# Batch 0's normalised x formed by ScalarE, both low weight parts by GpSimd, one transpose per part of a batch, and new orders on all engines

## The chip, the cores and the metric

One core of a Trainium2 chip. The metric is the device time of one execution in microseconds. The engines are TensorE (PE; its weight loads are PEld), VectorE (DVE), ScalarE (ACT), GpSimd (POOL) and the queue engine SyncE (SP), which issues every DMA of this kernel.

## What is computed

One pre-norm block on x of 4 batches, 512 tokens and 256 features. First attention with a linear kernel, then a gated feed-forward with ternary weights:

```
y   = layernorm(x)
Q,K = relu(y Wq' + bq) * decay, relu(y Wk' + bk) * decay ;  V = y Wv' + bv       # 16 heads of 16
out = (Q (K'V)) / (Q . sum_n K + 1e-6)
x   = x + out Wo' + bo
y2  = layernorm(x)
wu, wg, wd = ternary(W_up), ternary(W_gate), ternary(W_down)     # scale = mean|W|, round to -1, 0, 1
x   = x + (silu(y2 wu') * (y2 wg')) wd'
```

## The kernel before

There is one program per engine, and each is a list of calls written out by hand at the end of the engine's block; every call waits on semaphores for what it reads and for the buffers that it overwrites. So the order on each engine is fixed, and a call that waits holds up all that stands behind it on its engine. Most products are made in two parts, a high part (rounded by ACT) and a low part (value minus high part, by POOL or DVE), and TensorE multiplies hi by hi, hi by lo and lo by hi.

A batch goes through these stages. Attention: `norm1_stats` and `norm1_var` (DVE), `rstd_and_shift` (POOL, L405 to L409), k and q from x directly (`project_k`, `project_q` for batches 0 and 1, `project_kq` for 2 and 3, with the weight centred by `mean_of_weight` on PE, L1197, and `centre_weight` on DVE, L835), the bias (`bias_k`, `bias_q`, `bias_kq`), `sum_k`, the product of k and y (`high_kx`, `low_kx`), `sum_kv`, `mask_kv`, `turn_qz`, `fold_wo`, `attend`, `add_attention`. Batch 0's y is made by DVE in `norm1_first` (L824), the other batches' by ACT in `norm1` (L551). Feed-forward: `norm2` gives y2; batch 0's y2 is turned by PE (`turn_y2`, L1190); that of batches 1 to 3 is cast by ACT (`high_of_y2`, L618) and DVE (`low_of_y2`, L949) in two halves of 256 tokens, and each half of each part is turned by a transposing DMA that SP issues (L367): four a batch. For each of 8 slices e of the hidden width PE runs `up` and `gate` (four products of 512 columns each, two with the high and two with the low part of y2, L1370 and L1375), ACT `silu_of_up` and `high_of_hidden`, DVE `hidden` (L960), POOL `low_of_hidden`, and PE `down` (eight products of 256 columns). `up` or `gate` of slice e waits for `hidden` of slice e-2. One batch's feed-forward is interleaved with the next batch's attention in the PE list, so that PE has work while the other engines prepare.

Beside real work PE runs `keep_warm` products on zeros (L1433): 8 at the start, 6 behind the products of k, then 4, 3, 1 and 6. The first weight's low part is made by DVE (L842), the second by POOL (L420). The product of a pair of token tiles in batch 0, before:

```
mm(ps, xT_hi[:, d, tok], w_hi[:, d, c], ...)      # hi and lo alternate, behind a wait for w_lo
mm(ps, xT_hi[:, d, tok], w_lo[:, d, c], ...)
```

The transposing DMAs of one batch, before, in SP's queue, with the store of the batch before behind them:

```
for n, ready in enumerate((s_y2_hi, s_y2_lo)):
    for j in range(2):
        sp.wait_ge(ready, b * 2 + j + 1)
        sp.dma_start_transpose(y2T[(b + 1) % 2][n][:, part(j, T)], y2_part[n][:, part(j, SEQ)])...
```

Of the kernel before, what the change touches and what calls it, by code (L numbers as in the profile page):

```python
# [24 lines left out]
P = 128  # L25
BATCHES, SEQ, D = 4, 512, 256
# [3 lines left out]
LAST = BATCHES - 1  # L30
# [71 lines left out]
def preln_block(nc, x, xT, wk, wq, wvo, w_up, w_gate, w_down, const, out):  # L102
    with ExitStack() as ctx:
# [38 lines left out]
        out_scale = sb("out_scale", [1])  # L142

# [115 lines left out]
        y2T_in = [[sem(f"y2T_in{n}{j}") for j in range(2)] for n in range(2)]  # L259
# [8 lines left out]
        s_out, s_stored = sem("out_done"), sem("stored")  # L268

# [64 lines left out]
        def _(sp):  # L334
# [27 lines left out]
            for b in range(LAST):  # L362

                for n, ready in enumerate((s_y2_hi, s_y2_lo)):
                    for j in range(2):
                        sp.wait_ge(ready, b * 2 + j + 1)
                        sp.dma_start_transpose(y2T[(b + 1) % 2][n][:, part(j, T)], y2_part[n][:, part(j, SEQ)]).then_inc(y2T_in[n][j], 16)  # L367
                sp.wait_ge(s_out, b * 2 + 2)
                sp.dma_start(out[b].rearrange("(p t) d -> p t d", t=T), rows(x_all, b)).then_inc(s_stored, 16)
            for n, t in enumerate((slice(0, 2), slice(2, 3), slice(3, 4))):  # L370
                sp.wait_ge(s_out, LAST * 2 + n + 1)
                sp.dma_start(out[LAST].rearrange("(p t) d -> p t d", t=T)[:, t],
                             x_all[:, LAST * T + t.start:LAST * T + t.stop, :]).then_inc(s_stored, 16)
            sp.wait_ge(s_stored, (BATCHES + 2) * 16)
# [3 lines left out]
        def _(pool):  # L378
# [99 lines left out]
            x_and_bias(0, 0)  # L478
            round_weight(0, wu_raw)
            round_weight(1, wg_raw)  # L480
            x_and_bias(1, 0)
            rstd2_first(0)
            rstd2_first(1)
            add_halves_of_k(1)
            low_of_k(0, 1)
            add_pair_of_k(1)
            low_of_k(1, 1)
            low_of_y(0, 1)
            low_of_y(1, 1)
            low_of_hidden(0, 0)  # L490
            low_of_xT(0, 2)
            x_and_bias(0, 1)
            low_of_hidden(1, 0)
            rstd_and_shift(2)
            low_of_hidden(2, 0)
            x_and_bias(1, 1)
            low_of_xT(1, 2)
            low_of_hidden(3, 0)
            low_of_hidden(4, 0)
            rstd2_of(1)  # L500
            low_of_hidden(5, 0)
            low_of_y(0, 2)
            low_of_k(0, 2)
            add_halves_of_k(2)
            add_pair_of_k(2)
            low_of_k(1, 2)
            low_of_y(1, 2)
            rstd_and_shift(3)
            low_of_hidden(7, 0)
            low_of_y(0, 3)  # L510
            low_of_hidden(0, 1)
            x_and_bias(0, 2)
            low_of_hidden(1, 1)
            low_of_xT(0, 3)
            low_of_hidden(2, 1)
            x_and_bias(1, 2)
            low_of_xT(1, 3)
            low_of_hidden(3, 1)
            x_and_bias(0, 3)
            rstd2_of(2)  # L520
            low_of_k(0, 3)
            low_of_hidden(4, 1)
            low_of_k(1, 3)
            add_halves_of_k(3)
            low_of_y(1, 3)
            add_pair_of_k(3)
            low_of_hidden(5, 1)
            low_of_hidden(7, 1)
            low_of_hidden(0, 2)
            low_of_hidden(1, 2)  # L530
            x_and_bias(1, 3)
            low_of_hidden(2, 2)
            rstd2_of(3)
# [12 lines left out]
        def _(act):  # L546
            def norm1(j, b):
                act.wait_ge(s_shift1, b)
                act.wait_ge(s_y_lo, b * 2)
# [41 lines left out]
            def copy_ksum(b):  # L591
                act.wait_ge(s_ksumps, b + 1)
                nc.scalar.copy(ksum[:], ksum_ps[b][:, D:2 * D]).then_inc(s_ksum, 1)
# [19 lines left out]
            def high_of_y2(j, b):  # L613

                act.wait_ge(s_y2, b * 2 + j + 1)
                if b > 1:
                    act.wait_ge(y2T_in[0][j], 16 * (b - 1))
# [3 lines left out]
            def scales_of_up():  # L621
                act.wait_ge(inv_done, 1)
                nc.scalar.mul(up_scale[:], scale[:, 0:1], 1.0 / ACT_SCALE)
                nc.scalar.mul(hid_scale[:], inv_scale[:, 0:1], HID_SCALE / ACT_SCALE).then_inc(up_scaled, 1)

# [48 lines left out]
            high_of_m(0)  # L674
            sign_weight(0, quT)
            high_of_k(0, 1)
            relu_k(0, 1)
            norm1(0, 1)
            sign_weight(1, qgT)
            scales_of_up()  # L680
            high_of_y2T(0)
            high_of_k(1, 1)
            relu_k(1, 1)
            high_of_y2T(1)
            norm1(1, 1)
            high_of_y(0, 1)
            high_of_y(1, 1)
            silu_of_up(0, 0)
            silu_of_up(1, 0)
            copy_ksum(1)  # L690
            high_of_hidden(0, 0)
            silu_of_up(2, 0)
            copy_kxT(0, 1)
            copy_kxT(1, 1)
            high_of_xT(0, 2)
            high_of_hidden(1, 0)
            silu_of_up(3, 0)
            high_of_hidden(2, 0)
            silu_of_up(4, 0)
            high_of_qz(0, 1)  # L700
            sign_weight(2, qdT)
            high_of_xT(1, 2)
            high_of_qz(1, 1)
            high_of_m(1)
            high_of_hidden(3, 0)
            norm1(0, 2)
            silu_of_up(5, 0)
            high_of_hidden(4, 0)
            norm1(1, 2)
            high_of_y2(0, 1)  # L710
            high_of_y2(1, 1)
            silu_of_up(6, 0)
            high_of_hidden(5, 0)
            high_of_y(0, 2)
            high_of_k(0, 2)
            relu_k(0, 2)
            high_of_y(1, 2)
            high_of_xT(0, 3)
            silu_of_up(7, 0)
            high_of_k(1, 2)  # L720
            relu_k(1, 2)
            high_of_hidden(6, 0)
            high_of_xT(1, 3)
            high_of_hidden(7, 0)
            silu_of_up(0, 1)
            copy_ksum(2)
            silu_of_up(1, 1)
            norm1(0, 3)
            copy_kxT(0, 2)
            high_of_y(0, 3)  # L730
            high_of_hidden(0, 1)
            copy_kxT(1, 2)
            norm1(1, 3)
            silu_of_up(2, 1)
            high_of_qz(0, 2)
            high_of_qz(1, 2)
            high_of_hidden(1, 1)
            high_of_hidden(2, 1)
            high_of_m(2)
            silu_of_up(3, 1)  # L740
            silu_of_up(4, 1)
            high_of_hidden(3, 1)
            silu_of_up(5, 1)
            high_of_hidden(4, 1)
            high_of_k(0, 3)
            relu_k(0, 3)
            silu_of_up(6, 1)
            high_of_y2(0, 2)
            high_of_y2(1, 2)
            high_of_k(1, 3)  # L750
            relu_k(1, 3)
# [886 lines left out]
```

## Time and profile before

| | us |
|---|---|
| median of 3 runs (168.92 to 169.75) | 169.34 |
| the profiled execution, its own time | 169.14 |
| its span | 167.3 |
| TensorE busy | 157.5 (94%) |
| VectorE busy | 124.4 (74%) |
| GpSimd busy | 100.0 (60%) |
| ScalarE busy | 91.3 (55%) |

The span runs from the first to the last recorded instruction; 1.84 us of the execution lie around it. Times in the rows below count from the start of the span. A PE row's own length holds the time that its last product takes to come out; the distance of two starts is what the engine spends on one.

### The profile page before, as it was taken

How to read it: one execution, taken by the hardware profiler on the slowest of the kernel's cores; microseconds unless marked ns; L12 is line 12 of the kernel's file. 1: busy time of each engine (PE TensorE's matmuls, PEld its weight loads, DVE VectorE, ACT ScalarE, POOL GpSimd, SP SyncE). 2: the span in 40 equal slices, each digit the busy share in tenths (PEclk: the TensorE clock that was granted, in tenths of full speed). 3: DMA queues.
4: the chain of work that ended last, by engine and by line, in shares of the span. 5: the costliest groups of instructions: out<-in, count | busy, mean ns of one | idle time of the engine just before them, and what ended most of it. 6: DMA issues, size and time to landing. Idle time of an engine off the chain costs nothing.

```text
span 167.3 us, 2808 instructions
## 1 busy us (share of the span) xinstructions
PE 157.5 (94%) x1016; PEld 113.7 (68%) x1016; DVE 124.4 (74%) x242; ACT 91.3 (55%) x156; POOL 100.0 (60%) x101
## 2 busy tenths in 40 slices
PE   6979999999897999999999999999999999999980
PEld 2678788968664697767756885768877566555670
DVE  0599898899999839889998687849788773453171
ACT  3329693699376643894566227543461662546430
POOL 2489569938969585389794964863083450534500
PEclk9999999999999999999999999999999999999998
DMA  5999960000000000230003000410003033030003
GB/s 149 340 421 419 411 268 2 2 4 0 0 2 0 2 4 0 56 70 4 0 2 125 4 0 0 95 35 0 0 0 125 4 63 63 2 125 4 0 0 127
DMA packets 9710, 12.24 MB, mean 73 GB/s; under 512 B 6880, under 2 KB 7136, under 8 KB 9312
## 3 DMA queue, kind: packets, MB, share of 16 engines
q1 hardware_dynamic: 9696, 12.06, 21.0%
q8 instruction: 8, 0.13, 0.3%
q14 instruction: 6, 0.05, 0.1%
HBM read 8.39 MB, written 2.10 MB: 63 GB/s over the span
## 4 chain that ended last, share of the span: by engine, by line
PE 69%; POOL 11%; DVE 9%; ACT 5%; issue 2%; DVEq 0%; POOLq 0%
PE down L1408 8%; PE down L1407 8%; PE gate L1370 7%; PE up L1370 7%; PE up L1375 7%; PE gate L1375 7%; POOL k_lo L430 3%; PE down L1433 2%; POOL rstd L405 2%; PE bank_a L1335 2%; DVE stats L809 2%; POOL rounded L444 1%; DVE rounded L994 1%; ACT qgT L650 1%; POOL decayed_b L390 1%
## 5 line engine op out<-in xcount | busy, mean ns | idle before, releaser
L462 POOL TENSOR_TENSOR hid_lo<-hid,hid_hi 128x512 f16<-128x512 f32 x27 | 32.4, 1203 | 32.8 <-ACT hid_hi L638 32.8
L630 ACT ACTIVATE silu<-up,up_scale 128x512 f32<-128x512 f32 x32 | 21.8, 685 | 21.2 <-PE up L1375 21.2
L960 DVE SCALAR_TENSOR_TENSOR hid<-silu,hid_scale,gate 128x512 f32<-128x512 f32 x31 | 22.9, 742 | 12.4 <-ACT silu L630 8.8
L1407 PE MATMUL down<-qdT,hid_hi 128*128 128x256 f16 x120 | 27.8, 273 | 0.0
L1408 PE MATMUL down<-qdT,hid_lo 128*128 128x256 f16 x120 | 27.7, 273 | 0.0
L638 ACT CAST hid_hi<-hid 128x512 f16<-128x512 f32 x31 | 19.1, 616 | 15.7 <-DVE hid L960 10.3
L1407 PEld LDWEIGHTS down<-qdT,hid_hi 128*128 128x128 f16 x120 | 11.7, 98 | 3.8 <-issue 0.3
L414 POOL TENSOR_TENSOR y_lo<-y,y_hi 128x512 fp32r<-128x512 f32 x8 | 12.7, 1596 | 2.7 <-ACT y_hi L560 2.7
L1408 PEld LDWEIGHTS down<-qdT,hid_lo 128*128 128x128 f16 x120 | 11.8, 98 | 3.6
L430 POOL TENSOR_TENSOR k_lo<-kq,k_hi 128x512 fp32r<-128x512 f32 x8 | 10.3, 1292 | 4.2 <-ACT kq L589 4.2
L809 DVE BATCH_NORM_STATS2 stats<-x_all 128x6 f32<-128x256 f32 x32 | 11.5, 414 | 0.2
L824 DVE TENSOR_SCALAR y<-x_all,mv,rstd 128x256 f32<-128x256 f32 x20 | 10.4, 565 | 0.5 <-POOL rstd L401 0.4
L405 POOL TENSOR_TENSOR rstd<-var,minus_half 128x4 f32<-128x4 f32 x4 | 6.3, 1565 | 6.4 <-DVE var L820 6.4
L1370 PE MATMUL up<-rounded,quT 128*128 128x512 f16 x32 | 9.6, 380 | 0.0
L1370 PE MATMUL gate<-rounded,qgT 128*128 128x512 f16 x32 | 9.5, 380 | 0.0
L1375 PE MATMUL up<-rounded,quT 128*128 128x512 f16 x32 | 9.5, 379 | 0.0
L1375 PE MATMUL gate<-rounded,qgT 128*128 128x512 f16 x32 | 9.5, 379 | 0.0
L425 POOL TENSOR_TENSOR xT_lo<-xT_raw,xT_hi 128x512 fp32r<-128x512 f32 x6 | 8.4, 1398 | 1.5 <-ACT xT_hi L579 1.5
L1370 PE MATMUL up<-y2T_even,quT 128*128 128x512 f16 x28 | 8.4, 380 | 0.6 <-DVE hid L960 0.6
L967 DVE TENSOR_TENSOR hid_lo<-hid,hid_hi 128x512 f16<-128x512 f32 x4 | 4.0, 1011 | 6.3 <-ACT hid_hi L638 6.3
L455 POOL TENSOR_TENSOR xb<-x_all,cst 128x512 f32<-128x512 f32 x8 | 8.8, 1094 | 0.0
L1370 PE MATMUL gate<-y2T_even,qgT 128*128 128x512 f16 x28 | 8.4, 380 | 0.3 <-DVE hid L960 0.3
(215 smaller groups left out, 410.6 us busy)
## 6 DMA issues: line engine op xcount, KB each, us to landing
xT_raw<-in_xT_dram SPq DMA_DIRECT2D x3, 512.0 KB, 13.9
x_all<-in_x_dram SPq DMA_DIRECT2D x3, 512.0 KB, 14.6
out_dram<-x_all SPq DMA_DIRECT2D x3, 512.0 KB, 2.6
wu_raw<-in_w_up_dram SPq DMA_DIRECT2D x1, 1024.0 KB, 7.2
wg_raw<-in_w_gate_dram SPq DMA_DIRECT2D x1, 1024.0 KB, 10.0
wd_raw<-in_w_down_dram SPq DMA_DIRECT2D x1, 1024.0 KB, 13.3
x_all<-in_x_dram SPq DMA_DIRECT2D x2, 256.0 KB, 4.4
wvo_raw<-in_wvo_dram SPq DMA_DIRECT2D x1, 512.0 KB, 8.0
```

The lines of the kernel that those rows point to most:

```text
L414: nc.gpsimd.tensor_tensor(y_lo[:, t], y[:, t], y_hi[:, t].bitcast(F32), ALU.subtract).then_inc(s_y_lo, 1)
L430: nc.gpsimd.tensor_tensor(k_lo[:, t], k[:, t], k_hi[:, t].bitcast(F32), ALU.subtract).then_inc(s_k_lo, 1)
L462: nc.gpsimd.tensor_tensor(hid_lo[:, i], hid[:, i], hid_hi[:, i], ALU.subtract).then_inc(s_hid_lo, 1)
L630: nc.scalar.activation(silu[:, e % 2], up_ps[e % 2][:], ACT.Silu, scale=up_scale[:]).then_inc(s_silu, 1)
L638: nc.scalar.copy(hid_hi[:, e % HID_BUFS], hid[:, e % HID_BUFS]).then_inc(s_hid_hi, 1)
L809: nc.vector.bn_stats(stats[:, t], rows(x_all, b)[:, t])
L824: last = nc.vector.tensor_scalar(dst[:, t], rows(x_all, b)[:, t], mv[:, t, 0:1], rstd[:, t:t + 1], ALU.subtract, ALU.mult)
L960: nc.vector.scalar_tensor_tensor(hid[:, e % HID_BUFS], silu[:, e % 2], hid_scale[:], gate_ps[e % 2][:], ALU.mult, ALU.mult).then_inc(s_hid, 1)
L1370: mm(out_, w[:, d, part(e, P)], turned(0, d, b), start=d == 0, stop=False)
L1375: last = mm(out_, w[:, d, part(e, P)], turned(1, d, b), start=False, stop=d == DH - 1)
L1407: mm(ps, hid_hi[:, e % HID_BUFS, tok], qdT[:, e], start=e == 0 and (own or t % 2 == 0), stop=False, skip_group_check=True)
L1408: return mm(ps, hid_lo[:, e % HID_BUFS, tok], qdT[:, e], start=False, stop=e == E - 1, skip_group_check=True)
```

## The change

It does several things at once. (1) Batch 0's y is made by ACT (`norm1(0, 0)` and `norm1(1, 0)`), and POOL forms the shift for batch 0 too; `norm1_first` is gone. (2) Both low parts of the weights are made by POOL; DVE's `low_of_weight` is gone. (3) In batch 0's projections all hi by hi products come first, then those with the low weights, each behind its own wait. (4) Each part of y2 is turned by one DMA for the whole batch: two transposing DMAs of 512 tokens a batch in place of four of 256, each behind both halves. (5) The last batch is stored in two DMAs of 256 KB in place of one of 256 KB and two of 128 KB. (6) `scale_of_out` goes from DVE to ACT. (7) `q_times_ksum(0)` reads the sum of k from PSUM. (8) The orders on PE, DVE, ACT and POOL are new, the six `keep_warm` products behind the products of k now stand ahead of `mean_of_weight(0)`, and the later ones number 3, 2, 4, 1 and 2.

```diff
 (SP)
-                    for j in range(2):
-                        sp.wait_ge(ready, b * 2 + j + 1)
-                        sp.dma_start_transpose(y2T[(b + 1) % 2][n][:, part(j, T)], y2_part[n][:, part(j, SEQ)]).then_inc(y2T_in[n][j], 16)
+                    sp.wait_ge(ready, b * 2 + 2)
+                    sp.dma_start_transpose(y2T[(b + 1) % 2][n], y2_part[n]).then_inc(y2T_in[n], 16)
...
-            for n, t in enumerate((slice(0, 2), slice(2, 3), slice(3, 4))):
-                sp.wait_ge(s_out, LAST * 2 + n + 1)
+            for j in range(2):
+                sp.wait_ge(s_out, LAST * 2 + (1, 3)[j])
...
 (POOL)
+                if b == 2:
+                    pool.wait_ge(s_k, 4)
+                    pool.wait_ge(s_q, 4)
+                if b == 3:
+                    pool.wait_ge(s_kq, T)
...
-                if b:
-                    nc.gpsimd.tensor_tensor(shift1[:], minus_mean1[:], rstd1[:], ALU.mult).then_inc(s_shift1, 1)
+                nc.gpsimd.tensor_tensor(shift1[:], minus_mean1[:], rstd1[:], ALU.mult).then_inc(s_shift1, 1)
...
             decay_biases(0)
+            low_of_weight(0)
             pool.wait_ge(filled, 1)
             rstd_and_shift(0)
+            low_of_weight(1)
             pool.wait_ge(bqo_in, 16)
             decay_biases(1)
-            low_of_weight(1)
-            low_of_y(0, 0)
             low_of_k(0, 0)
             low_of_k(1, 0)
+            x_and_bias(0, 0)
+            low_of_y(0, 0)
             low_of_y(1, 0)
             low_of_xT(0, 1)
             low_of_xT(1, 1)
             rstd_and_shift(1)
-            x_and_bias(0, 0)
...
 (ACT)
+            high_of_weight(0)
             high_of_xT0(0)
-            high_of_weight(0)
             high_of_xT0(1)
             high_of_weight(1)
-            high_of_y(0, 0)
+            norm1(0, 0)
             high_of_k(0, 0)
             relu_k(0, 0)
+            high_of_y(0, 0)
             high_of_k(1, 0)
             relu_k(1, 0)
+            norm1(1, 0)
+            high_of_y(1, 0)
             sum_abs(0, wu_raw)
             copy_ksum(0)
-            high_of_y(1, 0)
             high_of_xT(0, 1)
             high_of_xT(1, 1)
+            copy_kxT(0, 0)
             sum_abs(1, wg_raw)
-            copy_kxT(0, 0)
             copy_kxT(1, 0)
...
             silu_of_up(6, 1)
+            copy_ksum(3)
             high_of_y2(0, 2)
             high_of_y2(1, 2)
...
+            silu_of_up(6, 2)
             high_of_y2(0, 3)
             high_of_y2(1, 3)
-            silu_of_up(6, 2)
...
 (DVE)
             norm1_var(0)
-            low_of_weight(0)
+            centre_weight(1)
             low_of_xT0(0)
             low_of_xT0(1)
-            centre_weight(1)
-            norm1_first(0)
             bias_k(0, 0)
             bias_k(1, 0)
-            norm1_first(1)
...
 (PE)
+                if b == 0:
+                    pe.wait_ge(s_w_hi, n + 1)
                 for ps, tok, i in pairs:
                     for d in range(DH):
                         mm(ps, xT_hi[:, d, tok], w_hi[:, d, c], start=i == 0 and d == 0, stop=False, skip_group_check=True)
+                if b == 0:
+                    pe.wait_ge(s_w_lo[n], 1)
+                for ps, tok, i in pairs:
+                    for d in range(DH):
                         mm(ps, xT_hi[:, d, tok], w_lo[:, d, c], start=False, stop=False, skip_group_check=True)
...
             keep_warm(WARM_PRODUCTS[0])
+            keep_warm(WARM_PRODUCTS[1])
             pe.wait_ge(mean_filled, 1)
             mean_of_weight(0)
...
             project_k(1, 0)
-            keep_warm(WARM_PRODUCTS[1])
+            keep_warm(3, down_ps[1])
             project_q(0, 0)
             project_q(1, 0)
             pe.wait_ge(filled, 1)
             sum_k(0)
-            sum_scale(0)
-            keep_warm(4, up_ps[0])
             high_kx(0, 0)
             high_kx(1, 0)
             low_kx(0, 0)
+            sum_scale(0)
             low_kx(1, 0)
             project_k(0, 1)
+            sum_scale(1)
+            keep_warm(2, down_ps[1])
             sum_kv(0)
-            sum_scale(1)
-            project_k(1, 1)
             turn_qz(0, 0)
             turn_qz(1, 0)
             fold_wo(0)
-            keep_warm(3, down_ps[1])
+            project_k(1, 1)
+            keep_warm(4, down_ps[1])
             attend(0, 0)
             attend(1, 0)
             project_q(0, 1)
             project_q(1, 1)
             keep_warm(1, up_ps[1])
             turn_y2(0)
-            keep_warm(6, up_ps[1])
+            keep_warm(2, up_ps[1])
             turn_y2(1)
...
```

The whole order of PE around the start of each later batch's feed-forward, after the change: batch 1, `project_kq(1, 2)`, down 1, `project_kq(2, 2)`, `project_kq(3, 2)`, up 6, down 2, up 7, down 3, gate 7, down 4 (all of batch 0), then `gate(0, 1)`. Batch 2: `sum_k(3)`, `high_kx` and `low_kx` of both halves, gate 7, down 4 (batch 1), `sum_kv(3)`, then `up(0, 2)`. Batch 3: `attend(1, 3)`, gate 3, up 3, down 0, gate 4, up 4, down 1, up 5, gate 5, up 6, gate 6, gate 7, down 2, down 3, up 7, down 4, down 5 (batch 2), then `up(0, 3)`.

## Rows read from the trace of the kernel before

**Rows 1.** The profile page, its first line.

```profile
span 167.3 us, 2808 instructions
```

**Rows 2.** Stretches: us, busy us (instructions) of PE, PEld, DVE, ACT, POOL; clock, DMA, GB/s.

```profile
38.50:62.00 23.50, 22.19 (x153) 16.51 (x152) 19.62 (x39) 15.06 (x26) 19.87 (x17) 1.00 0.01 1
62.00:160.20 98.20, 97.80 (x618) 67.63 (x617) 71.73 (x127) 51.28 (x91) 54.32 (x48) 1.00 0.12 33
```

**Rows 3.** Timeline, all engines, the first 9.5 us.

```profile
1.40 3.59 PE L1433 MATMUL down<-warm 128*128 128x512 f16 x8 [1.40 <-POOL warm L382]
...
4.37 1.33 PEld L1197 LDWEIGHTS gate<-wk_raw,mean_of 128*128 128x128 f32 x4 [0.28 <-issue]
...
4.79 1.31 PE L1197 MATMUL gate<-wk_raw,mean_of 128*128 128x256 f32 x4
...
6.14 0.69 DVE L835 TENSOR_TENSOR wk_raw<-wk_raw,gate 128x512 f32<-128x512 f32 x1 [6.14 <-PE gate L1197]
...
9.45 0.39 PE L1216 MATMUL up<-w_hi,xT_hi 128*128 128x256 f32 x1 [1.03 <-DVE w_lo L842]
```

**Rows 4.** Timeline, 12 to 23 us: fillers, POOL's low parts, PE's products of k.

```profile
12.41 1.47 PE L1433 MATMUL down<-warm 128*128 128x512 f16 x6
...
14.89 2.64 POOL L430 TENSOR_TENSOR k_lo<-kq,k_hi 128x512 fp32r<-128x512 f32 x2
...
19.31 0.39 PE L1291 MATMUL bank_b<-k_hi,y_hi 128*128 128x256 f32 x1
...
19.34 1.90 POOL L414 TENSOR_TENSOR y_lo<-y,y_hi 128x512 fp32r<-128x512 f32 x1 [1.80 <-ACT y_hi L560]
...
22.34 0.28 PE L1216 MATMUL gate<-w_hi,xT_hi 128*128 128x256 f32 x1
```

**Rows 5.** Timeline, 27 to 39 us: from the folded weight to the first feed-forward product.

```profile
27.76 1.03 PE L1335 MATMUL down<-wvo_raw,kvT 128*128 128x256 f32 x4
...
29.52 0.36 PE L1348 MATMUL bank_b<-m_hi,qz_hi 128*128 128x256 f32 x1
...
37.23 0.73 DVE L824 TENSOR_SCALAR y<-x_all,mv,rstd 128x256 f32<-128x256 f32 x2
...
38.51 0.38 PE L1393 MATMUL up<-y2T_even,quT 128*128 128x256 f16 x2
```

**Rows 6.** Timeline, 86 to 89.5 us: PE's wait on DVE.

```profile
88.21 0.63 PE L1313 MATMUL bank_b<-cst,qz 128*128 128x128 f32 x4 [0.40 <-DVE kvT L910]
```

**Rows 7.** Lines 367 and 369 on SP: issue of a DMA in ns, minimum, median, maximum.

```profile
L367 SPq DMA_TRANSPOSE rounded<-rounded x8: 1198/1264/1267, 68.1 to 138.1; - x8
...
L369 SPq DMA_DIRECT2D out_dram<-x_all x3: 333/343/352, 89.3 to 147.4; - x3
```

**Rows 8.** The page's DMA issues: KB each, median us from issue to landing.

```profile
out_dram<-x_all SPq DMA_DIRECT2D x1, 256.0 KB, 2.0
out_dram<-x_all SPq DMA_DIRECT2D x2, 128.0 KB, 2.6
rounded<-rounded SPq DMA_TRANSPOSE x8, 2.5
```

**Rows 9.** Timeline, batch 1's y2 from cast to use: ACT, SP, PE.

```profile
67.41 1.28 ACT L618 ACTIVATE rounded<-y 128x512 f16<-128x512 f32 x2 [2.96 <-DVE y L824]
...
68.06 5.19 SPq L367 DMA_TRANSPOSE rounded<-rounded  x4
...
70.23 0.40 PE L1251 MATMUL bank_b<-w_hi,xT_hi 128*128 128x512 f32 x1
...
71.63 0.28 PE L1407 MATMUL down<-qdT,hid_hi 128*128 128x256 f16 x1
...
74.25 0.59 PE L1370 MATMUL up<-rounded,quT 128*128 128x512 f16 x2
74.69 0.59 PE L1375 MATMUL up<-rounded,quT 128*128 128x512 f16 x2
75.12 0.59 PE L1370 MATMUL up<-rounded,quT 128*128 128x512 f16 x2
```

More of the change, by code:

```diff
@@ L258, in preln_block @@
         s_y2_hi, s_y2_lo = sem("y2_hi_done"), sem("y2_lo_done")
-        y2T_in = [[sem(f"y2T_in{n}{j}") for j in range(2)] for n in range(2)]
+        y2T_in = [sem(f"y2T_in{n}") for n in range(2)]
         s_up, s_gate, s_silu, s_hid, s_hid_hi, s_hid_lo, s_down = (
@@ L1224, in project_k @@
             def project_k(j, b):
-                if b == 0 and j == 0:
-                    pe.wait_ge(s_w_lo[0], 1)
                 if b == 1:
@@ L1232, in project_q @@
             def project_q(j, b):
-                if b == 0 and j == 0:
-                    pe.wait_ge(s_w_lo[1], 1)
                 if b == 1 and j == 0:
@@ L1366, in up_or_gate @@
                 if b and e == 0:
-                    for j in range(2):
-                        pe.wait_ge(y2T_in[0][j], 16 * b)
+                    pe.wait_ge(y2T_in[0], 16 * b)
                 for d in range(DH):
@@ L1371, in up_or_gate @@
                 if b and e == 0:
-                    for j in range(2):
-                        pe.wait_ge(y2T_in[1][j], 16 * b)
+                    pe.wait_ge(y2T_in[1], 16 * b)
                 for d in range(DH):
@@ L1496, in _ @@
             up(5, 0)
-            fold_wo(1)
+            attend(0, 1)
+            attend(1, 1)
             down(0, 0)
             gate(6, 0)
-            attend(0, 1)
-            attend(1, 1)
-            down(1, 0)
-            down(2, 0)
-            up(6, 0)
             project_kq(0, 2)
             project_kq(1, 2)
+            down(1, 0)
+            project_kq(2, 2)
+            project_kq(3, 2)
+            up(6, 0)
+            down(2, 0)
             up(7, 0)
             down(3, 0)
-            project_kq(2, 2)
@@ L1510, in _ @@
-            project_kq(3, 2)
+            gate(7, 0)
             down(4, 0)
-            gate(7, 0)
+            gate(0, 1)
+            up(0, 1)
+            gate(1, 1)
+            sum_k(2)
             down(5, 0)
-            up(0, 1)
-            up(1, 1)
-            gate(0, 1)
-            sum_k(2)
-            down(6, 0)
-            high_kx(1, 2)
             high_kx(0, 2)
             low_kx(0, 2)
-            gate(1, 1)
+            high_kx(1, 2)
             low_kx(1, 2)
+            down(6, 0)
@@ L1524, in _ @@
+            up(1, 1)
+            sum_kv(2)
+            down(7, 0)
+            turn_qz(0, 2)
             up(2, 1)
-            down(7, 0)
             gate(2, 1)
-            turn_qz(0, 2)
-            sum_kv(2)
+            turn_qz(1, 2)
+            fold_wo(2)
             up(3, 1)
             gate(3, 1)
-            turn_qz(1, 2)
-            fold_wo(2)
-            down(0, 1)
+            attend(0, 2)
+            attend(1, 2)
             gate(4, 1)
             up(4, 1)
-            attend(0, 2)
@@ L1537, in _ @@
-            attend(1, 2)
+            project_kq(0, 3)
+            project_kq(1, 3)
+            down(0, 1)
+            project_kq(2, 3)
+            project_kq(3, 3)
+            gate(5, 1)
             up(5, 1)
             down(1, 1)
-            project_kq(0, 3)
-            project_kq(1, 3)
-            project_kq(2, 3)
-            up(6, 1)
-            project_kq(3, 3)
-            gate(5, 1)
             gate(6, 1)
             down(2, 1)
-            gate(7, 1)
+            up(6, 1)
@@ L1549, in _ @@
+            up(7, 1)
             down(3, 1)
-            down(4, 1)
-            up(7, 1)
+            sum_k(3)
             high_kx(0, 3)
             low_kx(0, 3)
-            sum_k(3)
+            high_kx(1, 3)
+            low_kx(1, 3)
+            gate(7, 1)
+            down(4, 1)
+            sum_kv(3)
             up(0, 2)
             gate(0, 2)
-            high_kx(1, 3)
-            low_kx(1, 3)
             down(5, 1)
+            turn_qz(0, 3)
+            turn_qz(1, 3)
+            down(6, 1)
@@ L1560, in _ @@
             gate(1, 2)
-            down(6, 1)
-            sum_kv(3)
-            turn_qz(0, 3)
+            fold_wo(3)
             up(1, 2)
             down(7, 1)
-            turn_qz(1, 3)
-            fold_wo(3)
+            gate(2, 2)
             up(2, 2)
-            gate(2, 2)
             attend(0, 3)
```

353 lines of the change are left out of this document (180 added, 173 removed).

## The prediction

> **What bounds it now.** I read the page first for the span [rows 1], then the table of stretches. From 62.0 to 160.2 us TensorE is busy 97.8 of 98.2 us [rows 2]: there the kernel ends when PE has done its list, and another engine matters only where a PE instruction waits for it. From 38.5 to 62.0, 1.3 us are idle [rows 2]; ahead of that PE is kept busy with fillers, so its busy share says nothing and I followed batch 0's chain in the timeline. The change takes no product from PE but two fillers. So the time moves by three things alone: when batch 0's feed-forward starts on PE (38.51 us [rows 5], with the same attention work done ahead of it in both orders), how long PE waits behind that, and the tail. All sums are made against the profiled execution, 169.14 us with 1.84 us outside its span; the median of the runs is 0.2 above it. Some 0.5% (0.85 us) is what a measurement here can tell from no change.
>
> **The start (+1.3).** Eight fillers stand 3.59 us, 0.43 apart; six later ones take 1.47, 0.22 apart [rows 3, 4]: the 1.2 and the 2.4 GHz level, the second reached after some 4 us of unbroken products. The mean of the first weight starts at 4.79, right behind the fillers, and its weight load waited for nothing but issue [rows 3], so not for the transfer of the weight, which would cover six more fillers ahead of it. They cost between 6 x 0.22 = 1.3 and 6 x 0.43 = 2.6 us. I take two at the slow level and four at the fast one, 1.7, less 0.4 as the mean's four products then run at the fast level: the centred weight, at 6.14 on DVE [rows 3], comes 1.3 later, and the statistics queue behind it on DVE.
>
> **From there to the feed-forward (+0.7 in all).** What the edits give back: the first products of k no longer wait for the low weight (a 1.0 us wait at 9.45 [rows 3]); DVE loses 0.7 for a low weight and 2 to 3 us of normalising. Followed call by call, with each engine's own durations: x's high part at 9.2, hi by hi products at 9.3, products of k done 13.3, of q 16.8, POOL's low k at 17.7 (17.5 before [rows 4]). POOL is the next bound: it now has a low weight (1.3, as a low k takes), x plus bias (1.1) and both low y's (1.3 to 1.9 each [rows 4]) in a row, so y's low part is done near 22.0 against 21.2 [rows 4]. On ACT the second copy of the k-y product queues behind a 2 us sum of a weight, so `sum_kv` starts near 25.6, 1.2 later than before; DVE, relieved, catches up, and the folded weight stands at 27.8 as before [rows 5]. Then `project_k(1, 1)`, which ran earlier, and four fillers come ahead of `attend`: it starts at 31.0 against 29.52 [rows 5]. Fewer fillers follow; y2's second half is ready at 38.15 against 37.96 [rows 5], but the first half is normalised only then too, and its low part is there at 39.4. Net +0.7; -0.3 if POOL runs its low parts at 1.3 each, +1.7 if none of the start is won back.
>
> **Feed-forward of batch 0 (-0.8), batch 2's turn (-0.4).** DVE gives up `scale_of_out`, and the new order puts up and gate 2 and 3 ahead of what waits. Of the waits before (1.3 in all [rows 2]) I find about 0.5 left, most of it ahead of `attend(0, 1)`, as the rounding of the third weight stands on DVE between the two low parts of q. Bounds -1.3 and +0.5. The 0.40 behind the masked product at 88.21 [rows 6] goes: two more PE calls now stand ahead of that turn. Bounds -0.4 and +0.3 for a new wait of the same kind. ACT's new work (normalising batch 0, three scales of one column) lies beside PE; its cost on the path is in the head's sum. Waits added on POOL at batches 2 and 3 ask for things long done.
>
> **The transposes (+2.8).** This decides. Before, SP issues four of them back to back, 5.19 us for a batch, each issue 1.26 and landing 2.5 after its start [rows 7, 8, 9], 1.25 behind its issue. PE's first product with the low part is at 74.69 [rows 9], the fourth landed at 74.5. After, two DMAs of double size follow each other behind the second half's cast. Let i be the issue of one; the low part lands 2i + 1.35 behind the second cast. No row shows i. It is at least 1.26 (as if size cost nothing) and at most 2.5 (twice). A plain DMA of four times the size issues in 0.34 [rows 7], so about 0.35 to 0.4 is not the transposing; I take 0.4 once and 0.86 twice: i = 2.1, landing 5.55 behind the cast. Store and load queues of SP stand empty then, and the batch's store behind waits for its own later event.
>
> What PE leaves for it, with 0.87 for a unit (an up, gate or down; 75.12 less 74.25 [rows 9]), 1.40 for a `project_kq` (71.63 less 70.23 [rows 9]) and 1.5 for a k-y product (two in 3.03, 22.34 less 19.31 [rows 4]), 0.43 more to the low part:
> - Batch 1: from the end of `project_kq(1, 2)`, 7 units and two `project_kq`, 9.3 us. The second cast is ready at 4.1 (bias 0.9, norm 1.4, five ACT calls of 0.6 partly beside them). 9.65 against 9.3: wait 0.35.
> - Batch 2: from the end of `sum_k(3)`, two k-y products, 2 units, `sum_kv` 0.9: 6.05. ACT copies the sum, then casts twice (1.28 [rows 9]): 1.8. 7.35: wait 1.3.
> - Batch 3: from the end of `attend(1, 3)`, 16 units: 14.3. The casts now stand behind the silu of up 6, the ninth unit: 10.0. 15.5: wait 1.2.
>
> Sum 2.85; with i = 1.26 none waits (SP then waits for the low cast), with i = 2.5 it is 5.2. Nothing behind can make it up: PE has no other idle time [rows 2].
>
> The Trainium skill bears on this, "DMA: Bandwidth & Descriptors", section "Anatomy of one DMA — SWDGE (gpsimd) path": it gives a DMA a fixed cost of about 2.0 us and a variable one of bytes over 436 GB/s, so one large transfer should beat two halves. By that, an estimate, a transpose of 256 KB would land 0.3 us later than one of 128 KB, and all three waits would be gone. The trace agrees for 128 KB (2.5 to landing), but the page's path is another queue's.
>
> **The tail (0).** The last compute is the same; the last store is 256 KB in place of 128 KB. 256 KB landed in 2.0, 128 KB in 2.6 with others in flight [rows 8]: -0.6 to +0.6, I take 0.
>
> Sum: +0.7 - 0.8 - 0.4 + 2.8 = +2.3, so 171.4; with the median's 0.2 some 171.5.
>
> **Rivals.** (1) Flat issue: i stays near 1.3, the transposes hide, +0.7 - 0.8 - 0.4 = -0.5; with the relief of DVE carried through to the feed-forward (the head's bound of -0.3) -1.5: 167.6 to 168.6, 168.1 in the middle, faster. For it: the landing is mostly latency. Against: 1.26 of issue against 0.34 for a plain DMA. It decides where i falls below 1.4, the point at which batch 2 stops waiting (2i + 3.15 = 6.05). The page's rule gives this outcome. (2) A middle i near 1.7: waits of 0.5 and 0.4, +0.4, 169.7: no change. (3) The head keeps its late start, with i = 2.1: +1.0 more, 172.5; for it, POOL's chain has no slack from 12 to 24 us. (4) The fillers do not delay, since the mean waits for something else there: the head -0.6 in place of +0.7, 170.2; against it the load's wait on issue alone [rows 3].
>
> **Chances.** Forecast (171 to 172) 0.32; (3) and doubled issue, to 173.5, 0.20; (1) 0.22; (2) 0.18; (4) 0.08. Faster than 168.5: 0.20, most of (1). Within 168.5 to 170.2: 0.28, (2), (4) and the rest of (1). Slower: 0.52. The range from 168.0 to 173.0 leaves out a tenth on either side; the forecast's own is 170.4 to 172.6.
>
> **What would show it.** Right: L367 has six rows near 2.1 us; at `gate(0, 1)`, `up(0, 2)` and `up(0, 3)` PE stands idle up to the low part's product, L1375; `centre_weight` at 7.4; the feed-forward at about 39.2 with its low part at 39.4. Wrong: issues of 1.3 and no idle time at those three places, or a centred weight at 6.1. If all three waits are there but the time is below 170, it was the head that gained.

## The result, and the profile after

| | before | after |
|---|---|---|
| median | 169.35 us (168.92 to 169.79, 7 runs) | 168.55 us (168.39 to 168.86, 7 runs) |
| span of the profiled execution | 167.3 us | 166.6 us |
| VectorE busy | 124.4 us | 114.0 us |

The ratio is 0.995 with a 95% interval of 0.9933 to 0.9967: 0.8 us less, as large as the 0.5% that the prediction took for the least a measurement can tell here. The forecast was 2.2 us more. The parts of the change moved the time by much more than that; they cancel. I follow them in order of time, after against before.

**The start.** The page's first line, and the timeline of the first 9 us of the changed kernel:

```profile
span 166.6 us, 2800 instructions
...
1.40 5.75 PE L1440 MATMUL down<-warm 128*128 128x512 f16 x14 [1.40 <-POOL warm L383]
...
6.99 1.03 PE L1204 MATMUL gate<-wk_raw,mean_of 128*128 128x256 f32 x4
...
8.05 0.69 DVE L851 TENSOR_TENSOR wk_raw<-wk_raw,gate 128x512 f32<-128x512 f32 x1 [8.05 <-PE gate L1204]
```

Fourteen fillers take 5.75 us where eight took 3.59 [rows 3]: the six cost 2.16, and the mean of the weight starts at 6.99 in place of 4.79. Its four products are then at the higher clock level (1.03 us against 1.31), so the centred weight is 1.9 late.

**On the way to the feed-forward.** The timeline from 19 to 29 us, VectorE, GpSimd and PE:

```profile
19.05 2.53 POOL L419 TENSOR_TENSOR y_lo<-y,y_hi 128x512 fp32r<-128x512 f32 x2
...
21.46 2.71 DVE L903 TENSOR_SCALAR den<-q_sum 128x64 f32<-128x64 f32 x1
21.54 2.58 POOL L430 TENSOR_TENSOR xT_lo<-xT_raw,xT_hi 128x512 fp32r<-128x512 f32 x2
...
26.65 1.22 DVE L909 SCALAR_TENSOR_TENSOR qz<-kq,z 128x1024 f32<-128x1024 f32 x1
...
28.54 1.06 PE L1322 MATMUL up<-cst,qz 128*128 128x128 f32 x8 [1.99 <-DVE inv_scale L1005]
```

The denominator of batch 0 is an instruction over 64 columns; the cheapest of the four in this kernel takes 0.19. This one takes 2.71 and ends at 24.17, when GpSimd's two low parts of xT end (24.12). The kernel before forms it behind the statistics of batch 1, where it met the same two low parts (21.20 to 23.73) and took 1.22:

```profile
22.56 1.22 DVE L890 TENSOR_SCALAR den<-q_sum 128x64 f32<-128x64 f32 x1
```

All that VectorE has behind the denominator is late, and PE waits 2.0 us at 26.5: qz is there at 27.87, and the scales that VectorE forms right behind it, and that free PE's bank, end the wait. The folded weight, at 27.76 before [rows 5], stands at 29.44. So nothing of the late start is won back: the first product of the feed-forward stands at 40.43 against 38.51 before [rows 5], the first with a low part at 41.01 against 38.73.

```profile
40.43 0.38 PE L1400 MATMUL gate<-y2T_even,qgT 128*128 128x256 f16 x2
...
41.01 0.39 PE L1404 MATMUL gate<-y2T_even,qgT 128*128 128x256 f16 x2 [0.20 <-DVE y2T_even L955]
```

**The feed-forward of batch 0.** The table of stretches has 0.19 us of idle PE from 40.4 to 62.0, where before had 1.31 from 38.5 [rows 2]:

```profile
40.40:62.00 21.60, 21.41 (x151) 16.27 (x149) 18.57 (x38) 16.27 (x29) 17.32 (x16) 1.00 0.01 2
62.00:160.20 98.20, 97.80 (x618) 67.65 (x618) 64.97 (x124) 51.61 (x94) 53.25 (x48) 1.00 0.13 33
```

By the start of the product behind them, the sixteen half products end 2.3 us later than before (44.43 against 42.15); `attend(1, 1)` ends at 60.28 against 61.70, but with two units of 0.87 fewer ahead of it, so only 0.3 later. Some 2.0 us came back in between. They are PE's waits of the kernel before, of which its list of waits from 42 to 62 us names three. By the distance of starts these three are 0.74, 0.69 and 0.44 us; no such wait of PE is left there after.

```profile
PE up L1370 <- DVE hid L960: 0.6, 1, 0.6
PE bank_b L1291 <- POOL k_lo L430: 0.4, 1, 0.4
PE gate L1370 <- DVE hid L960: 0.3, 1, 0.3
```

**The transposes.** The line of SP's transposes (ns: minimum, median, maximum), and the page's landing times:

```profile
L368 SPq DMA_TRANSPOSE rounded<-rounded x4: 1239/1318/1337, 68.7 to 137.0; - x4
L368 SPq DMA_TRANSPOSE y2T_even<-rounded x2: 1232/1234/1237, 109.4 to 110.8; - x2
...
rounded<-rounded SPq DMA_TRANSPOSE x4, 3.3
y2T_even<-rounded SPq DMA_TRANSPOSE x2, 3.1
```

Twice the size costs 1.23 to 1.34 us to issue, against 1.26 [rows 7], and 3.1 to 3.3 to land, against 2.5 [rows 8]. PE goes straight through at `gate(0, 1)`. At `up(0, 2)` and `up(0, 3)` it stops before the low part:

```profile
113.23 0.59 PE L1378 MATMUL up<-y2T_even,quT 128*128 128x512 f16 x2
...
113.99 0.60 PE L1382 MATMUL up<-y2T_even,quT 128*128 128x512 f16 x2 [0.17 <-DMA y2T_even<-rounded]
...
139.86 0.59 PE L1378 MATMUL up<-rounded,quT 128*128 128x512 f16 x2
...
140.68 0.60 PE L1382 MATMUL up<-rounded,quT 128*128 128x512 f16 x2 [0.23 <-DMA rounded<-rounded]
```

Two products of 512 columns take 0.43 where nothing waits [rows 9]; here the rows start 0.76 and 0.82 apart, so 0.33 and 0.39 are lost. (The row's own bracket is shorter, since the row before holds the time that its product takes to come out.) The wait for batch 2's masked product [rows 6], 0.57 by the distance of starts, is gone.

**The tail.** PE's last product starts at 162.70 (162.44 before) and VectorE's last instruction ends at 164.10 (163.86), yet the span ends 0.7 earlier.

```profile
163.35 1.11 SPq L373 DMA_DIRECT2D out_dram<-x_all x2
163.63 0.47 DVE L1185 SCALAR_TENSOR_TENSOR x_all<-bank_a,out_scale,x_all 128x256 f32<-128x256 f32 x1
```
```profile
q14 instruction: 5, 0.04, 0.1%
...
SPq L103 <- DMA out_dram<-x_all: 1.7, 1, 1.7
```

The kernel before, the same two rows:

```profile
q14 instruction: 6, 0.05, 0.1%
...
SPq L103 <- DMA out_dram<-x_all: 2.6, 1, 2.6
```

From VectorE's last instruction to the end are 2.50 us, against 3.44. Together: start and head +2.3, feed-forward of batch 0 -2.0, batch 2's turn -0.6, transposes +0.7, tail -0.9: -0.5. The spans differ by 0.7; the rest lies in gaps of PE of 0.2 and less behind 62 us.

### The profile page after: what moved, and what is told of

Same layout as the page of the kernel before. It is cut to its first block, busy times and chain, and to the rows that moved or that the text cites. A ratio compares the mean times of both kernels' runs of the same rounds, so it can differ in the third digit from the quotient of the medians.

```text
span 166.6 us, 2800 instructions
## 1 busy us (share of the span) xinstructions
PE 157.0 (94%) x1014; PEld 114.2 (69%) x1014; DVE 114.0 (68%) x236; ACT 94.1 (56%) x163; POOL 98.1 (59%) x103
## 4 chain that ended last, share of the span: by engine, by line
PE 73%; DVE 10%; POOL 5%; DMA 4%; ACT 3%; issue 2%; DVEq 1%; SPq 1%; ACTq 0%; POOLq 0%
PE up L1382 7%; PE gate L1378 7%; PE up L1378 7%; PE gate L1382 7%; PE down L1414 7%; PE down L1415 6%; PE down L1440 4%; POOL rounded L449 2%; DMA rounded<-rounded 2%; DMA y2T_even<-rounded 2%; DVE stats L829 2%; DVE den L903 2%; PE bank_a L1344 2%; ACT rounded L627 1%; POOL rstd L411 1%
## 5 line engine op out<-in xcount | busy, mean ns | idle before, releaser
L467 POOL TENSOR_TENSOR hid_lo<-hid,hid_hi 128x512 f16<-128x512 f32 x27 | 31.4, 1172 | 36.8 <-ACT hid_hi L655 36.8
L1415 PE MATMUL down<-qdT,hid_lo 128*128 128x256 f16 x120 | 27.8, 272 | 0.0
L419 POOL TENSOR_TENSOR y_lo<-y,y_hi 128x512 fp32r<-128x512 f32 x8 | 10.9, 1369 | 1.0 <-ACT y_hi L567 1.0
L592 ACT ACTIVATE k_hi<-kq 128x512 fp32r<-128x512 f32 x8 | 5.0, 628 | 8.3 <-DVE kq L883 8.0
L1440 PE MATMUL down<-warm 128*128 128x512 f16 x23 | 8.2, 514 | 1.4 <-POOL warm L383 1.4
L558 ACT ACTIVATE y<-x_all,shift,rstd 128x256 f32<-128x256 f32 x16 | 8.7, 593 | 0.4 <-POOL shift L414 0.4
L1382 PE MATMUL up<-y2T_even,quT 128*128 128x512 f16 x28 | 8.3, 379 | 0.2 <-DMA y2T_even<-rounded 0.2
L1378 PE MATMUL up<-y2T_even,quT 128*128 128x512 f16 x28 | 8.3, 379 | 0.0
```

Of the source, the lines that this page charges most:

```text
L419: nc.gpsimd.tensor_tensor(y_lo[:, t], y[:, t], y_hi[:, t].bitcast(F32), ALU.subtract).then_inc(s_y_lo, 1)
L467: nc.gpsimd.tensor_tensor(hid_lo[:, i], hid[:, i], hid_hi[:, i], ALU.subtract).then_inc(s_hid_lo, 1)
L1378: mm(out_, w[:, d, part(e, P)], turned(0, d, b), start=d == 0, stop=False)
L1382: last = mm(out_, w[:, d, part(e, P)], turned(1, d, b), start=False, stop=d == DH - 1)
L1415: return mm(ps, hid_lo[:, e % HID_BUFS, tok], qdT[:, e], start=False, stop=e == E - 1, skip_group_check=True)
L1440: mm(bank[:, 0:width], warm[:, 0:P], warm[:, 0:width], start=True, stop=True)
```

## The experiments

Each was timed against the kernel before on the same chip; the ratio is to that, with its 95% interval.

### The stores of the last batch

`before_two_stores` gives the kernel before the two stores of the change; `after_three_stores` gives the changed kernel the three of before.

```diff
-            for n, t in enumerate((slice(0, 2), slice(2, 3), slice(3, 4))):
-                sp.wait_ge(s_out, LAST * 2 + n + 1)
...
+            for j in range(2):
+                sp.wait_ge(s_out, LAST * 2 + (1, 3)[j])
...
```

> The kernel before with nothing changed but the last batch's stores: two of 256 KB in place of one of 256 KB and two of 128 KB. Theory: the whole net gain of the change comes from here; SP's last wait on a store falls from 2.6 to about 1.7 us, the stretch from PE's last product (162.4) to the end from 4.9 to about 4.0, and the time from 169.35 to about 168.4 (ratio 0.995). Rival: the tail is the same within 0.3 us, as the prediction had it, the 0.9 that the change's tail is shorter has to do with what runs ahead of it, and the time stays at 169.1 to 169.5.

> The changed kernel with the three last stores of the kernel before. Theory: SP's last wait is back at 2.6 us and the time at 169.4, where the kernel before stands, so that all other parts together come to nothing. Rival: 168.5, as the tail does not depend on how the stores are cut; then the gain lies in the work of PE ahead of it.

Measured: 169.21 us, 1.0004 (0.9984 to 1.0024), with SP's last wait at 2.8; and 168.99, 0.9986 (0.9966 to 1.0006), with 1.7. The wait did not go with the stores. From VectorE's last instruction to the end are 3.59 with two stores in the kernel before and 2.64 with three in the changed one. My theory of the tail fell; how the stores are cut is worth nothing here, as the prediction had it. The 168.99 lies between the two forecasts, but not by its tail: in the profiled execution, of 169.48, PE's clock falls on the way to the feed-forward (last section).

### Five more instructions on VectorE

What the long tails had in common is the sixth transfer on the queue q14 instruction, so I gave VectorE five more instructions:

```diff
+            for i in range(5):
+                nc.vector.memset(pad[:, i:i + 1], 0.0)
             centre_weight(0)
```

> The changed kernel with five one-column memsets on VectorE added ahead of its list, on a tile that nothing reads; VectorE waits for PE there until 8 us, so they cost nothing themselves. They bring VectorE to the number of instructions that it has in the kernel before. Theory, after the cut of the stores was shown not to matter: the tail of the kernel before is longer by 0.9 us because a small transfer (8 KB, seen behind the stores' data; the page counts 6 of the queue q14 instruction before and 5 after) fetches VectorE's last instructions ahead of the end. With five more it is back: 6 in the page, SP's last wait 2.6 us in place of 1.7, the time 169.4. Rival: the fetch belongs to another engine's list (GpSimd's or ScalarE's, which also changed length) or has no part in it; then 5 stay, the wait is 1.7 and the time 168.5.

```profile
PE 156.9 (94%) x1014; PEld 114.1 (68%) x1014; DVE 114.2 (68%) x241; ACT 94.1 (56%) x163; POOL 98.1 (59%) x103
...
q14 instruction: 6, 0.05, 0.1%
...
SPq L103 <- DMA out_dram<-x_all: 2.8, 1, 2.8
...
165.70:166.60 0.90, 0.00 (x0) 0.00 (x0) 0.00 (x0) 0.00 (x0) 0.00 (x0) 1.00 0.05 16
```

These are rows of the page, of SP's waits and of the table of stretches. VectorE's last instruction ends at 164.10 as in the changed kernel, the span at 167.6 in place of 166.6. From 165.7 to 166.6, behind the stores' data, 16 GB/s are moved where the changed kernel has 2. Time 169.15, ratio 1.0007 (0.9981 to 1.0033): the gain is gone. So the long tail comes with VectorE's instruction count (242 on the page before, 236 after, 241 here; a run below with 240 has five transfers and the short tail). With the sixth transfer ahead of the end SP's wait for the last store ends about 1.0 us later; that it loads VectorE's list fits the count, but by what way it holds up the store no run shows. The Trainium skill, "Runtime: NRT & Kernel Launch", section "Instruction fetch mechanics", has the sequencers load their lists block by block while they run and calls the cost of a crossing mostly hidden. Here the one in the tail came with 1.0 us, and the measurement decides; what the others cost no run shows.

### Four transposes of half the size

```diff
-                    sp.wait_ge(ready, b * 2 + 2)
-                    sp.dma_start_transpose(y2T[(b + 1) % 2][n], y2_part[n]).then_inc(y2T_in[n], 16)
+                    for j in range(2):
+                        sp.wait_ge(ready, b * 2 + j + 1)
+                        sp.dma_start_transpose(y2T[(b + 1) % 2][n][:, part(j, T)], y2_part[n][:, part(j, SEQ)]).then_inc(y2T_in[n][j], 16)
```

> The changed kernel with four transposing DMAs of 256 tokens a batch, each behind its own half's cast, in place of two of 512. Theory: SP issues them one after the other at 1.26 us each, the fourth starts 3.8 us behind the first cast and lands 2.5 later, 6.3 behind the first cast against 5.5 with two; PE's idle time at up(0, 2) and up(0, 3) grows from 0.33 and 0.39 to about 1.4 and 1.1, none at gate(0, 1), and the time goes from 168.55 to about 170.3. Rival: it is the landing, which took 3.2 us in place of 2.5, and not the issue that sets the low part's arrival; halves land earlier, both waits go, and the time is 167.9.

171.37 us, 1.0129 (1.0101 to 1.0157). SP's line and PE at the two places:

```profile
L369 SPq DMA_TRANSPOSE rounded<-rounded x8: 1197/1264/1272, 67.6 to 140.8; - x8
...
113.64 0.59 PE L1380 MATMUL up<-y2T_even,quT 128*128 128x512 f16 x2
115.75 0.59 PE L1385 MATMUL up<-y2T_even,quT 128*128 128x512 f16 x2 [1.52 <-DMA y2T_even<-rounded]
...
141.61 0.59 PE L1380 MATMUL up<-rounded,quT 128*128 128x512 f16 x2
143.43 0.59 PE L1385 MATMUL up<-rounded,quT 128*128 128x512 f16 x2 [1.22 <-DMA rounded<-rounded]
```

The idle time is 1.68 and 1.39 in place of 0.33 and 0.39, none at `gate(0, 1)`: 2.35 us more, somewhat beyond what I expected. Four issues in a row, and not the longer landing of the larger transfers, set when the low part is there; at these two sizes an issue costs the same. With this kernel's shorter distances from cast to use the old form costs 2.3 us: without the double-size transposes the new order is slower than the kernel before.

### The six fillers at the front

`after_no_front_six` takes one line out of the changed kernel; `before_front_six` moves that line in the kernel before, from behind the products of k to the front.

```diff
             keep_warm(WARM_PRODUCTS[0])
-            keep_warm(WARM_PRODUCTS[1])
             pe.wait_ge(mean_filled, 1)
```

> The changed kernel without the six fillers ahead of the mean of the first weight (eight are left there, none is put elsewhere). Theory: the mean starts at 4.8 us in place of 6.99, the centred weight at 6.1 in place of 8.05, the feed-forward of batch 0 starts 1 to 2 us earlier than 40.43, and the time is 166.6 to 167.6. First rival: the chain of GpSimd and VectorE from 12 to 28 us, not PE, sets the start of the feed-forward, and the time is 168.3 to 168.7. Second rival: without unbroken fillers the granted clock of PE is at its lower level for the products of the first 15 us, they take twice as long, and the time is 169 or more.

> The kernel before with its six fillers from behind the products of k moved ahead of the mean of the first weight, as in the change, and nothing else. Theory: the centred weight comes at 8.1 us in place of 6.14, the chain of statistics, bias and low parts behind it 2 us later, of which 0.5 is won back where the six fillers stood; the feed-forward starts at 39.5 to 40.5 in place of 38.51, and the time goes from 169.4 to 170.5 to 171.4. Rival: the low parts of GpSimd and VectorE have that much slack, and the time stays within 0.4 of 169.4.

166.62 us, 0.9851 (0.9822 to 0.988); and 170.73, 1.008 (1.0052 to 1.0108). In the first the mean starts at 4.79 and the feed-forward at 37.95, in the second at 7.20 and at 40.62. In both lists what the mean loses arrives almost whole at the feed-forward. PE's granted clock reads 1.00 from 5.2 to 15 us without the six, so the second rival falls as well.

### What holds the denominator

Three runs bear on the 2.71 us. The first changes the instruction to one with two inputs, the second makes GpSimd wait for it:

```diff
-                nc.vector.tensor_scalar(den[:], q_sum[:], Z_EPS, None, ALU.add).then_inc(s_den, 1)
+                nc.vector.scalar_tensor_tensor(den[:], q_sum[:], Z_EPS, q_sum[:], ALU.add, ALU.max).then_inc(s_den, 1)
```
```diff
             low_of_y(1, 0)
+            pool.wait_ge(s_den, 1)
             low_of_xT(0, 1)
```

> The changed kernel with the denominator formed by a VectorE instruction that reads two tensors (the larger of q_sum + 1e-6 and q_sum, the same value) in place of one that reads one. Theory: the instruction of one input (2.71 us where others of its kind take 0.19, ending as GpSimd's two low parts of xT end) is held up because it shares something with GpSimd that an instruction of two inputs does not take alone or waits less for; it falls to 0.3 or less, PE's wait of 2.0 at 26.5 us shrinks to 1.5 at the most, since the product of the mask comes next, the feed-forward starts 0.5 us earlier than 40.43, and the time is 168.0. Rival: two inputs are held up in the same way, the instruction still ends where GpSimd's ends, and the time stays at 168.5.

> The changed kernel with one wait on GpSimd: its two low parts of batch 1's xT start only when the denominator is formed. Theory: the denominator (2.71 us) waits only for GpSimd's next operation, which had taken what the two share; it falls to 0.2, GpSimd starts 0.1 to 0.3 later, qz comes 2.5 us earlier, PE's wait of 2.0 at 26.5 us goes and one of about 1.5 for the masked product takes its place, the feed-forward starts 0.5 earlier than 40.43, and the time is 168.0. Rival: the denominator is long for a reason of its own and stays at 2 us or more; then GpSimd's chain is 2 us late too and the time is 169 or more.

> The changed kernel unchanged, beside the three below on the same chip. Every theory expects 168.3 to 168.8, 5 transfers of the queue q14 instruction and a denominator of 2.7 us; what is read off it is how far single executions lie apart, since the profile of the same list with three stores showed a granted clock at its lower level from 28.6 to 32.2 us and took 169.5.

With two inputs, 168.18 us, 0.9949 (0.992 to 0.9978), no different from the changed kernel. In the profiled execution, the longest of twelve at 169.87, the instruction is as long, ending where GpSimd's pair ends:

```profile
21.00 2.74 DVE L903 SCALAR_TENSOR_TENSOR den<-q_sum 128x64 f32<-128x64 f32 x1
21.07 2.58 POOL L430 TENSOR_TENSOR xT_lo<-xT_raw,xT_hi 128x512 fp32r<-128x512 f32 x2
```

With GpSimd behind it, 167.22, 0.9892 (0.9859 to 0.9925), against 168.70, 0.9963 (0.9943 to 0.9983), for the changed kernel on that chip:

```profile
20.50 0.20 DVE L904 TENSOR_SCALAR den<-q_sum 128x64 f32<-128x64 f32 x1
20.78 2.57 POOL L430 TENSOR_TENSOR xT_lo<-xT_raw,xT_hi 128x512 fp32r<-128x512 f32 x2 [0.17 <-ACT xT_hi L587]
23.36 1.21 DVE L910 SCALAR_TENSOR_TENSOR qz<-kq,z 128x1024 f32<-128x1024 f32 x1
...
26.28 1.82 DVE L924 TENSOR_TENSOR kvT<-kv_full,cst 128x256 f32<-128x256 f32 x1
```

So the denominator is held by GpSimd's next operations and by nothing of its own; my theory that two inputs would pass fell. The hold is narrowly decided: in the run without the six fillers no wait keeps the two apart, and it takes 0.20 all the same.

```profile
19.45 0.20 DVE L903 TENSOR_SCALAR den<-q_sum 128x64 f32<-128x64 f32 x1
19.51 2.60 POOL L430 TENSOR_TENSOR xT_lo<-xT_raw,xT_hi 128x512 fp32r<-128x512 f32 x2
```

By the recorded starts GpSimd is 0.06 us behind here and 0.08 in the changed kernel, where it wins; the trace does not tell why. The Trainium skill, "SBUF — State Buffer", section "SBUF: two separate sides", says that VectorE and GpSimd share one pair of ports under an exclusive lock, that a VectorE instruction with two inputs in SBUF asks for it as those of a fast mode do, and that the loser waits for the whole instruction. The trace agrees: 2.71 with one input, 2.74 with two, 0.20 when GpSimd is not there. It waits for two of GpSimd's instructions in a row, 2.58 us together.

Of the gain the profile shows 0.3 us: from the mean's start to the feed-forward are 33.1 us against 33.4, since PE's wait of 2.0 became one of 1.7 for the masked product kvT, which runs beside GpSimd's rounding and takes 1.82 (0.42 in the changed kernel, ahead of the rounding). The other 1.2 of the medians are not settled by a profile; the last section has what bears on them.

### The part that names the change

```diff
 (ACT)
-            norm1(0, 0)
...
-            norm1(1, 0)
...
 (DVE)
+            norm1_first(0)
             bias_k(0, 0)
             bias_k(1, 0)
+            norm1_first(1)
```

> The changed kernel with batch 0's normalised x formed by VectorE again, its first half ahead of the bias of the first k and its second behind that of the second, as in the kernel before; ScalarE's two calls for it are gone, GpSimd still forms the shift. This undoes the part that the change is named for. Theory: the first half comes in the path (0.99 us less the 0.34 that VectorE waits there), the second runs beside a low part of GpSimd and is stretched to 2 or 3 us, which is more than the 1.19 that VectorE waits; the bias of q is 1 to 2 us late, the feed-forward starts about 1 us later and the time is 169.5. Rival: PE's list has enough idle time from 18 to 28 us, nothing moves, and the time stays at 168.5; then the part that names the change is worth nothing.

168.11 us, 0.993 (0.9906 to 0.9955): no loss. The profiled execution shows what happens. The first half is stretched to 1.77 and the bias behind it is late, so the feed-forward starts at 41.09, 0.66 later; but the denominator, which now meets GpSimd at another moment, takes 0.20, and PE's wait at `up(0, 3)` is gone. That execution, the longest of eight, took 168.74, 0.3 more than the changed kernel's profiled one. By the ratios (0.993 here, 0.995 and 0.9963 for the changed kernel) moving x's normalising to ScalarE gains nothing that can be told.

### The casts of batch 3, and a kernel that beats both

`after_casts_ahead` has `silu_of_up(6, 2)` behind the two casts again; `after_best` has four edits: that one, no six fillers at the front, GpSimd behind the denominator, and

```diff
+            pool.wait_ge(s_kv, 1)
             round_weight(0, wu_raw)
```

> The changed kernel with ScalarE's order of the kernel before in one place: the two casts of batch 3's y2 ahead of the silu of slice 6 of batch 2, in place of behind it. Theory: the casts start 0.5 to 1.5 us earlier than 134.56, the transposes with them, PE's idle 0.39 ahead of the low part at up(0, 3) is gone, and the time is 168.1. Rival: the casts wait for y2 itself, the transposes do not move and the time is 168.5; or the silu that now comes later holds up up or gate of slice 7 by as much.

> Four edits of the changed kernel at once, to beat both: without the six fillers ahead of the mean of the first weight; GpSimd's low parts of batch 1's xT behind the denominator; its rounding of the first weight of the feed-forward behind batch 0's masked product, which took 1.66 us beside it in the kernel without the six fillers and 0.42 alone; the casts of batch 3 ahead of the silu. Theory: from the 166.6 without the six fillers, 1.2 less as PE's wait of 1.5 for the masked product shrinks to 0.3, and 0.4 less at up(0, 3): 165.0. Rival: the rounding that is now 1 us later holds up what stands behind it on GpSimd (x plus bias of the second half, then the two reciprocal deviations of the second norm), the feed-forward starts as before at 37.95, and the time is 166.3.

The casts alone: 168.80, 0.9966 (0.994 to 0.9992), no different from the changed kernel beside it. They start at 134.68 with `up(0, 3)` at 140.68 (134.56 and 139.86 after), so they moved 0.7 ahead against PE, but the second low cast did not: it follows the first at once on VectorE, and now runs beside a low part of `hidden` on GpSimd. It takes 1.64 in place of 0.68, GpSimd's 1.61 in place of 1.15, and PE's idle time falls only from 0.39 to 0.25. All four: 164.97 us, 0.9744 (0.9717 to 0.9771). The masked product no longer meets the rounding, and PE waits 0.3 for it, in place of 1.5 in the run that only leaves out the six fillers:

```profile
24.94 0.42 DVE L925 TENSOR_TENSOR kvT<-kv_full,cst 128x256 f32<-128x256 f32 x1
...
25.46 1.98 POOL L449 TENSOR_SCALAR rounded<-wu_raw,inv_scale 128x2048 f32<-128x2048 f32 x1 [0.93 <-DVE kvT L925]
...
36.42 0.38 PE L1402 MATMUL gate<-y2T_even,qgT 128*128 128x256 f16 x2
```

## Why the prediction was wrong

- **What bounds it**: right. Every gain or loss but the tail's is PE's start or a wait of PE.
- **The start, +1.3**: the mechanism was right (the mean waited for nothing but the fillers), the size short: the six cost 2.16, within the bounds of 1.3 to 2.6, and the centred weight comes 1.9 later. By the distance of starts, four of them run at the lower level and two near the higher; I took it the other way round.
- **From there to the feed-forward, +0.7 in all**: this step failed. It let VectorE, relieved of its normalising, catch up, with the folded weight at 27.8; that stood at 29.44, and the start was carried through whole (+1.9 at the first product, +2.3 at the first low one). Its meetings with GpSimd took from what VectorE was spared. The denominator's 2.7 us are worth 0.3 by themselves, as the masked product beside the rounding is the next to be late; with both kept apart, in the kernel with four edits, the feed-forward starts 31.7 us behind the mean in place of 33.4. The rival of the late start kept was right here, and went beyond its +1.0.
- **Feed-forward of batch 0, -0.8**: right in sign, mis-sized: it was -2.0. I took 1.3 us of idle time from the table of busy time [rows 2] and left 0.5 of it; a PE row's length covers part of a wait behind its last product, so that three waits alone are 1.9 by the distance of starts, and none of them is left.
- **Batch 2's turn, -0.4**: right, 0.57 by starts.
- **The transposes, +2.8**: the term that decided, and it failed. The issue of a double-size transpose was taken as 2.1 us; it is 1.23 to 1.34, as the first rival had it. Against that rival, too, the landing grew by 0.6 to 0.8, and two waits of 0.33 and 0.39 stayed: +0.7. The Trainium skill, "DMA: Bandwidth & Descriptors", section "Anatomy of one DMA — SWDGE (gpsimd) path", gives a DMA on that path a fixed cost and a variable one of bytes over 436 GB/s. The trace agrees in that one large transfer beats two halves (by 2.3 us in the run with halves); but the landing of this queue's transposes grew by 0.7, not by the 0.3 estimated from the page's figure.
- **The tail, 0**: right for the stores, but the tail fell by 0.9 for a reason that I had not looked for: six instructions fewer on VectorE, of which five bring the long tail back together with a sixth transfer on q14 instruction. That is as large as the whole gain.

Without the last the change would have made no difference that can be told (1.0007 with the five instructions back). The first rival's time, 167.6 to 168.6, was met, but by another sum than its own: right in the issue, it met the time by luck in the rest.

## What to carry to other kernels

Where the price of an operation at a new size is not in the trace, the fixed part may be all of it: a transposing DMA twice as large issued in the same time here, and splitting it cost 2.3 us. A filler ahead of the first instruction of a chain without slack is paid in full at the other end. A VectorE instruction whose duration differs several times between calls is worth a look at what GpSimd runs at that moment; one wait that puts the two in order brought the median from 168.70 to 167.22 us (0.3 of it traced in the profile), while moving work from VectorE to ScalarE brought nothing that can be told.

## What I had not expected of the hardware

The end of the kernel moved by 1.0 us with five idle instructions on VectorE. In fourteen profiles the stretch from VectorE's last instruction to the end is 3.43 to 3.59 us where the page counts six transfers of q14 instruction (four profiles), and 2.44 to 2.64 where it counts five (ten profiles).

The start of the first weight's mean differs between executions of one list: behind the same fourteen fillers it stood at 6.04 to 7.35 us in ten profiles, as the granted clock reached 2.4 GHz sooner or later. In three profiles with the mean at 6.2 to 6.5 and PE's wait of 2.0 us still in (the three stores, the two inputs, the casts), the clock fell back to 1.2 GHz for some 3.4 us behind that wait, and the feed-forward started at 41.2 to 41.5 in place of 40.4 to 40.8. The stretch from 28.4 to 32.4 us of the last of these, and of the changed kernel; the clock is the third number from the end:

```profile
28.40:32.40 4.00, 4.00 (x19) 3.66 (x18) 3.50 (x8) 2.99 (x6) 4.00 (x3) 0.57 0.00 0
```
```profile
28.40:32.40 4.00, 3.86 (x27) 3.42 (x28) 3.97 (x10) 2.87 (x6) 3.92 (x5) 1.00 0.00 0
```

In the profile with GpSimd behind the denominator the mean stood at 6.04, and the clock stayed up behind its shorter wait of 1.7; that an early start is kept there and given back in the changed kernel would account for most of its gain of 1.5 us. The granted clocks of its six executions fit that: four, the profiled one among them, have 0.999 and spans of 165.0 to 165.3, two have 1.00 and 166.0 and 166.4, where the changed kernel on that chip has 166.2 to 166.8 at 1.00. It was not tried by itself.
